# Key-distance products read from neighbouring columns, one variance for two norms, and causal sums by a column of ones

**Profiler page.** One profiled execution on the slowest core, in us unless ns is written; L12 is line 12 of the kernel. 1 busy time (PEld: TensorE's weight loads), 2 busy tenths in 40 slices (PEclk: granted clock), 3 DMA queues, 4 the chain that ended last, 5 costly groups with the idle time before them and its releaser, 6 DMA issues. The chain is left out here.

```text
span 1409.3 us, 26553 instructions
## 1 busy us (share of the span) xinstructions
PE 1241.9 (88%) x11338; PEld 797.7 (57%) x11338; DVE 902.3 (64%) x1365; ACT 833.6 (59%) x994; POOL 74.0 (5%) x41
## 2 busy tenths in 40 slices
PE   5899999999999999999999738987377689999995
PEld 2445555555555555545555424765245678888883
DVE  5345756656666566566575615446758899999982
ACT  3446766766667677666676722502034478888872
POOL 0000000000000000000000000003002101111110
PEclk9999999999999999999999958978788699999998
DMA  6327466566575764665754562430105499999981
GB/s 222 92 60 137 74 136 134 82 140 116 99 150 93 133 139 76 144 125 97 151 97 77 101 199 88 120 67 24 37 23 228 159 304 372 365 359 367 368 299 45
DMA packets 301365, 214.93 MB, mean 153 GB/s; under 512 B 233520, under 2 KB 259760, under 8 KB 301104
## 3 DMA queue, kind: packets, MB, share of 16 engines
q1 hardware_dynamic: 298944, 207.74, 56.2%
q0 software_dynamic: 2304, 5.51, 2.0%
HBM read 147.15 MB, written 12.58 MB: 113 GB/s over the span
## 5 line engine op out<-in xcount | busy, mean ns | idle before, releaser
L653 PE MATMUL x_ring<-ctx_s,wk_s 128*128 128x402 f16 x1536 | 275.6, 333 | 6.2 <-DVE ctx_s L122 2.5
L653 PE MATMUL x_ring<-wv_s,ctx_s 128*128 128x512 f16 (+1 forms) x1248 | 280.3, 379 | 0.0
L1597 DVE SCALAR_TENSOR_TENSOR e_w<-e_raw,e_w 128x2048 f16<-128x2048 f32 x90 | 204.1, 2285 | 27.9 <-ACT e_w L1593 27.9
L653 PEld LDWEIGHTS x_ring<-ctx_s,wk_s 128*128 128x128 f16 x1536 | 149.7, 98 | 124.2 <-DVE x_kT L559 4.5
L653 PEld LDWEIGHTS x_ring<-wv_s,ctx_s 128*128 128x128 f16 (+1 forms) x1248 | 123.4, 99 | 139.9
L1593 ACT ACTIVATE e_w<-e_raw 128x2048 f16<-128x2048 f32 x90 | 169.5, 1902 | 0.0
L1805 PE MATMUL e_ps<-e_outT,e_w 128*128 128x128 f16 x2880 | 165.4, 220 | 2.6 <-DVE e_w L1597 1.4
L1805 PEld LDWEIGHTS e_ps<-e_outT,e_w 128*128 128x128 f16 x2880 | 163.3, 98 | 3.3 <-DVE e_w L1597 1.6
L492 ACT ACTIVATE x_prob<-x_ps_s,x_shift 128x1608 f32<-128x1608 f32 x64 | 102.5, 1601 | 79.5 <-PE x_ps_s L653 79.5
L653 PE MATMUL x_ps_s<-x_kT,x_q_s 128*128 128x402 f16 x768 | 144.8, 338 | 3.9 <-DVE x_kT L559 3.9
L559 DVE SCALAR_TENSOR_TENSOR x_prob_s<-x_prob,x_prob_s 128x1601 f16<-128x1601 f32 x64 | 116.7, 1824 | 28.0 <-ACT x_prob_s L508 28.0
(11 more groups left out here) (249 smaller groups left out, 1188.8 us busy)
## 6 DMA issues: line engine op xcount, KB each, us to landing
e_raw<-in_w SPq DMA_DIRECT2D x90, 1024.0 KB, 7.2
ctx_raw<-in_ctxT SPq DMA_DIRECT2D x32, 804.0 KB, 5.7
x_mask_raw<-in_mask SPq DMA_DIRECT2D x16, 400.2 KB, 6.2
x_probT<-x_prob_s SPq DMA_TRANSPOSE x128, 4.5
scratch_q_rel<-p_x SPq DMA_DIRECT2D x8, 256.0 KB, 3.7
scratch_q_rel<-p_attnT SPq DMA_DIRECT2D x8, 256.0 KB, 3.8
q_rel<-scratch_q_rel SPq DMA_DIRECT2D x4, 512.0 KB, 7.3
rows<-in_bias_row POOLq DMA_DIRECT2D x1, 1536.0 KB, 11.0
```

Source lines behind the costliest of these rows:

```text
L653: last = nc.tensor.matmul(out, a(i), b(j), start=(start and n == 0), stop=(stop and n == 2))
L1597: self.nc.vector.scalar_tensor_tensor(out=self.part(n, 1), in0=self.raw[:, n % RAW], scalar=W_SCALE, in1=self.part(n, 0), op0=ALU.mult, op ...
```

**Timings so far.**

| what | value |
|---|---|
| time, median of 3 (lowest, highest) | 1410.77 us (1410.41, 1411.01) |
| profiled execution, its own time | 1411.22 us |
| profiled execution, span of the trace | 1409.3 us |
| PE busy over the span | 1241.9 us (88%) |
| DVE busy | 902.3 us (64%) |
| ACT busy | 833.6 us (59%) |
| key distances, first to last matmul | 907.99 to 929.2 us |
| barrier into self attention, first score product | 948.84 us |
| last of the four weight transfers of the low-rank stage: issued, from issue to landing | 1005.64 us, 4.8 us |
| first transpose of the low-rank stage | 1016.27 us |
| causal attention, first score product and end of the last output | 1052.63 us, 1078.93 us |

**Task.**

```python
# self attention (8 batches, 64 tokens, 16 heads of 32)
pos_emb = dist_emb[pos_l - pos_r + M - 1]
rel_q = jnp.einsum('bhld,lrd->bhlr', q, pos_emb)
rel_k = jnp.einsum('bhrd,lrd->bhlr', k, pos_emb)      # the key distances
scores = (scores + rel_q + rel_k) / sqrt(D)
...
# x enters the last part through a layer norm, and _forward norms it again
x = x + _L0_ffn_ref(_layernorm(x, axis=-1), ...)
h = x * g1 * jax.lax.rsqrt(jnp.mean(x * x, axis=-1, keepdims=True) + EPS)   # _rmsnorm(x, g1)
c = h @ w_down                                         # 512 -> 256
q, k, v = _rope(split(c @ wq), pos), _rope(split(c @ wk), pos), split(c @ wv)
...
attn = jax.nn.softmax(scores, axis=-1)                 # causal, 16 heads of 16
o = jnp.einsum('bhqk,bhkd->bhqd', attn, v)
```

**Change tried.** The tile `kp` is laid out with the key position ahead of batch and head pair, so that the 64 columns of one product are neighbours; the writes into it are then the ones with a stride (128 bytes between elements of one batch). In the low-rank stage, the mean square of a layer-normed row is taken as var / (var + eps), so that both norms come from one variance: one square root of a pair of values, `g` straight from `x2`, and `f` computed later, behind the transposes. The weight `g1` is folded into the rows of `down` by four ScalarE instructions ahead of that square root. In causal attention the values get a column of ones for each head; the output product gives the sums, and VectorE's eight `reduce_sum` and eight reciprocals give way to eight reciprocals read from PSUM.

```diff
@@ project_stage
-                                                    kp[:, i, :, :, r].rearrange("p b a -> p (b a)"),
+                                                    kp[:, i, r].rearrange("p b a -> p (b a)"),
...
                         nc.scalar.activation(
-                            kp[:, 0, :, 2 * c + j, :], kT_s[:, 0, c, :].rearrange("p (b s) -> p b s", s=S), ACT.Copy,
+                            kp[:, 0, :, :, 2 * c + j].rearrange("p s b -> p b s"), kT_s[:, 0, c, :].rearrange("p (b s) -> p b s", s=S), ACT.Copy,
...
                         nc.vector.tensor_scalar_mul(
-                            kp[:, 1, :, 2 * c + j, :], kT_s[:, 1, c, :].rearrange("p (b s) -> p b s", s=S),
+                            kp[:, 1, :, :, 2 * c + j].rearrange("p s b -> p b s"), kT_s[:, 1, c, :].rearrange("p (b s) -> p b s", s=S),
@@ attention (causal)
-                        ps[two * S:(two + 1) * S, 6 + t % 2, p * 2 * dk:(p + 1) * 2 * dk],
-                        probT[:, t, p, two * S:(two + 1) * S], vz[:, :, t, h * dk:(h + 1) * dk],
+                        ps[two * S:(two + 1) * S, 6 + t % 2, p * 2 * (dk + 1):(p + 1) * 2 * (dk + 1)],
+                        probT[:, t, p, two * S:(two + 1) * S], vz[:, :, t, h, :],
...
-        def sums(b):
-            t, two = divmod(b, 2)
-            dve.wait_ge(exp_ready, b + 1)
-            chain.link(nc.vector.reduce_sum(total[:, t, two, :], prob[:, t, :, two, :], AX.X))
-            chain.link(nc.vector.reciprocal(rtotal[:, t, two, :], total[:, t, two, :]))
-
         def outputs(t):
             dve.wait_ge(o_ps, t + 1)
-            o = ps[:, 6 + t % 2, 0:NP * 2 * dk].rearrange("p (a b d) -> p a b d", b=2, d=dk)
+            o = ps[:, 6 + t % 2, 0:NP * 2 * (dk + 1)].rearrange("p (a b d) -> p a b d", b=2, d=dk + 1)
+            for b in range(2):
+                chain.step(nc.vector.reciprocal(rtotal[:, t, b, :], o[:, :, b, dk]))
+            chain.wait()
...
         for b in range(B):
             soft(b)
-            if b >= 2:
-                sums(b - 2)
             if b >= 5 and b % 2:
                 outputs(b // 2 - 2)
-        sums(B - 2)
-        sums(B - 1)
@@ low_rank_stage
-                pe.wait_ge(w_in, 64)
+                pe.wait_ge(down_ready, NK)
...
-                norm.scalar(nc, act)
-                rms.scalar(nc, act)
+                act.wait_ge(w_in, 64)
+                for k in range(NK):
+                    nc.scalar.activation(down[:, k, :], down[:, k, :], ACT.Copy,
+                                         scale=keep["bias"][:, B_G1 + k:B_G1 + k + 1]).then_inc(down_ready, 1)
+                act.wait_ge(std_ready, 2)
+                nc.scalar.activation(root[:], std[:], ACT.Sqrt).then_inc(root_ready, 1)
...
-                    nc.scalar.activation(vz[:, two], ps[:, 6:8, :].rearrange("p a (b n) -> p (a b) n", n=L), ACT.Copy,
-                                         scale=const[:, C_PARITY + two:C_PARITY + two + 1])
+                    nc.scalar.activation(vz[:, two, :, :, 0:DL], ps[:, 6:8, :].rearrange("p a (b h n) -> p (a b) h n", h=H, n=DL),
+                                         ACT.Copy, scale=const[:, C_PARITY + two:C_PARITY + two + 1])
+
+                    nc.scalar.copy(vz[:, two, :, :, DL],
+                                   const[:, C_PARITY + two:C_PARITY + two + 1].unsqueeze(2).broadcast_to([P, NT, H]))
...
-                norm.vector(nc, dve, chain, x2, 1e-5)
-                for t in range(NT):
-                    last = nc.vector.tensor_scalar(f[:, t, :], x2[:, t, :], norm.mom[:, t, 0:1],
-                                                   norm.rstd[:, t:t + 1], ALU.subtract, ALU.mult)
...
-                rms.vector(nc, dve, chain, f, 1e-5, about_zero=True)
-                for t in range(NT):
-                    nc.vector.scalar_tensor_tensor(out=g[:, t, :], in0=f[:, t, :], scalar=rms.rstd[:, t:t + 1],
-                                                   in1=rows[:, R_G1, :], op0=ALU.mult, op1=ALU.mult).then_inc(g_ready, 1)
+                eps = 1e-5
+                for t in range(NT):
+                    chain.step(nc.vector.bn_stats(stats[:, t, :], x2[:, t, :]))
+                chain.wait()
+                for t in range(NT):
+                    chain.step(nc.vector.bn_aggr(mom[:, t, :], stats[:, t, :]))
+                chain.wait()
+                nc.vector.tensor_scalar(std[:, 0], mom[:, :, 1], 1.0 + eps, eps * eps, ALU.mult, ALU.add).then_inc(std_ready, 1)
+                nc.vector.tensor_scalar_add(std[:, 1], mom[:, :, 1], eps).then_inc(std_ready, 1)
+                dve.wait_ge(root_ready, 1)
+                chain.link(nc.vector.reciprocal(rstd[:], root[:]))
+                for t in range(NT):
+                    nc.vector.tensor_scalar(g[:, t, :], x2[:, t, :], mom[:, t, 0:1], rstd[:, 0, t:t + 1],
+                                            ALU.subtract, ALU.mult).then_inc(g_ready, 1)
                 for k in range(NK):
                     dve.wait_ge(gT_ps, k + 1)
                     nc.vector.tensor_copy(gT[:, k, :], ps[:, k, :]).then_inc(gT_ready, 1)
+                for t in range(NT):
+                    nc.vector.tensor_scalar(f[:, t, :], x2[:, t, :], mom[:, t, 0:1], rstd[:, 1, t:t + 1],
+                                            ALU.subtract, ALU.mult)
@@ build
             keep["kp"] = keep["kz"][:, B // 2:].bitcast(F16).rearrange("p b h s -> p (b h s)").rearrange(
-                "p (i b a s) -> p i b a s", i=2, b=B, a=NP)
+                "p (i s b a) -> p i s b a", i=2, b=B, a=NP)
...
-            for n, shape, dt in (("kT_s", [P, 2, NL, T], F16), ("qz", [P, 2, B, H, S], F16), ("vz", [P, 2, NT, L], F32),
+            for n, shape, dt in (("kT_s", [P, 2, NL, T], F16), ("qz", [P, 2, B, H, S], F16), ("vz", [P, 2, NT, H, DL + 1], F32),
```

More of the change, by code:

```diff
@@ L231, in _ @@
                     last.then_inc(q_ps, 1)
-BQ, BK, BV, B2Q, B2K = 0, 4, 8, 12, 16
-B_ALL = 20
+BQ, BK, BV, B2Q, B2K, B_G1 = 0, 4, 8, 12, 16, 20
+B_ALL = 24
 def iteration(p, jobs, early=(), middle=(), start=False):
@@ L774, in pe_product @@
     return last
-R_BO, R_B2V, R_B2O, R_GAMMA, R_BETA, R_G1, R_G2 = range(7)
-R_ALL = 7
+R_BO, R_B2V, R_B2O, R_GAMMA, R_BETA, R_G2 = range(6)
+R_ALL = 6
 EMB_BASE = D - S
@@ L1038, in attention @@
     probT = keep["probT"]
-    biggest, total, rtotal = (sb(n, [P, NT, 2, NP]) for n in ("biggest", "total", "rtotal"))
+    biggest, rtotal = (sb(n, [P, NT, 2, NP]) for n in ("biggest", "rtotal"))
     ps = ctx.enter_context(nc.psum_tensor(name + "_ps", [P, 8, 512], F32))
@@ L1124, in outputs @@
                     nc.vector.tensor_tensor(
-                        dst[b * S:(b + 1) * S, :, h, :], o[h * S:(h + 1) * S, :, b, :],
+                        dst[b * S:(b + 1) * S, :, h, :], o[h * S:(h + 1) * S, :, b, 0:dk],
                         rtotal[h * S:(h + 1) * S, t, b, :].unsqueeze(2).broadcast_to([S, NP, dk]),
@@ L1406, in low_rank_stage @@
                  for i in range(4)]
-        norm, rms = Norm(nc, ctx, "l_norm"), Norm(nc, ctx, "l_rms")
+        stats, mom = sb("stats", [P, NT, 6]), sb("mom", [P, NT, 2])
+        std, root, rstd = (sb(n, [P, 2, NT]) for n in ("std", "root", "rstd"))
         ps = ctx.enter_context(nc.psum_tensor("l_ps", [P, 8, 512], F32))
@@ L1413, in low_rank_stage @@
             sem, ("w_in", "dve_done", "g_ready", "gT_psum", "gT_ready", "c_psum", "c_ready", "qk_psum", "v_psum"))
-        rot_ready, rot_ps, hi_ready, lo_done = map(sem, ("rot_ready", "rot_psum", "hi_ready", "lo_done"))
+        rot_ready, rot_ps, hi_ready, lo_done, down_ready, std_ready, root_ready = map(
+            sem, ("rot_ready", "rot_psum", "hi_ready", "lo_done", "down_ready", "std_ready", "root_ready"))
         with nc.Block() as block:
@@ L2090 @@
         "bias_col": np.concatenate([columns(n) for n in ("L0_xattn_WQ_b", "L0_xattn_WK_b", "L0_xattn_WV_b",
-                                                        "L0_attn_bq", "L0_attn_bk")], axis=1),
+                                                        "L0_attn_bq", "L0_attn_bk", "L0_ffn_g1")], axis=1),
         "bias_row": np.stack([a[n] for n in ("L0_xattn_WO_b", "L0_attn_bv", "L0_attn_bo", "L0_attn_ln_gamma",
-                                            "L0_attn_ln_beta", "L0_ffn_g1", "L0_ffn_g2")]),
+                                            "L0_attn_ln_beta", "L0_ffn_g2")]),
         "w2q": a["L0_attn_Wq"], "w2k": a["L0_attn_Wk"], "w2v": a["L0_attn_Wv"], "w2o": a["L0_attn_Wo"],
```

**Effect.** The kernel now needs 1.1% less time.

| | before | changed |
|---|---|---|
| time, median (lowest, highest) | 1410.77 us (1408.17, 1411.11), 5 runs | 1393.55 us (1391.26, 1400.45), 5 runs |
| ratio, 95% interval | | 0.989 (0.9866, 0.9913) |
| span of the profiled execution | 1409.3 us | 1398.7 us |

The account below looks back on a forecast made before the run. The prediction took TensorE's key distances, bound by reading columns 128 bytes apart, to set the project stage's end. It summed 17 us less there, plus low-rank and causal gains, to 20.4 us less, 1390.4; it predicted 1391 us, range 1387 to 1398.

Parts of the forecast that it names:

- The products are bound by reading far-off columns, and will take about 5.5 us: Key distances in the project stage: 192 products at 27 ns each, about 5.5 us instead of 21.47, 16 us less.
- The rival, that weight loads keep the pace near 100 ns: Key products stay near 100 ns and strided writes cost several microseconds each: about 1415 us; no chance of its own given.
- The clock stays at 1.00 in the key products, so the value product behind them gains 2 us: Value product behind the key products: starts at full clock, about 13.7 us left of 15.70, 2 us less.
- Strided writes into the key tile cost 0.5 us: Project stage: the now strided writes into the key tile were counted as a loss of 0.5 us.
- Writes of several microseconds each: Key tile writes on ScalarE and VectorE, joined with products staying near 100 ns: about 1415 us; no separate chance given.
- The landing of the query distances comes close and costs 0.5 us: Before self attention: turned query distances land near 929 us, self attention would begin near 931; 0.5 us counted as loss.
- The low-rank stage gains 1.9 us, as ScalarE scales the weights ahead of the root: Low-rank stage: last weight lands at 1010.4 us, g ready near 1014.3 instead of 1016.2, 1.9 us less.
- Two copies of ones cost ScalarE 0.5 us: Causal attention: ScalarE's two copies of ones were counted as 0.5 us more.
- Causal attention gains 2 us though VectorE drops 5.4 us of sums: Eight sums of 0.68 us go, but the last exponential, transposes and outputs set the end: 2 us less.

**Why the prediction was right, and where a term was wrong.**

The forecast was 1391 us, within 1387 to 1398 us; 1393.55 us was measured, 17.2 us less than before. The main cause is the key-distance products. Run back to back, 192 of them took 21.3 us when each read 64 columns 128 bytes apart, and 5.6 us when it read 64 neighbours: 15.7 us less, of which 8.5 us were given back by slower writes into the same tile. With that layout changed alone, the kernel took 1395.98 us beside 1407.54 us for the kernel before.

- **The products are bound by reading far-off columns, and will take about 5.5 us.** Right, within 0.1 us. The reason was to be read in the trace before: the products ran at the same rate at a granted clock of 1.00 and of 0.50 (2.4 and 1.2 GHz), so TensorE's own speed set nothing. The rate itself was misread, as 100 ns a product from 30 or 31 matmuls counted in 3 us; such a count takes in matmuls under way at the window's edges and, in the first window, three query distances. Of the products, 40 began at clock 1.00, 110.8 ns apart, and 152 at 0.50, 111.0 ns apart. The score products, read as 27 ns each in the same way, are 29 ns apart. Other layouts showed how the time goes with the addresses: 111 ns for a product that reads single columns 128 bytes apart, 58 ns in runs of 2 (4 bytes), 30 ns in runs of 4, 29 ns in runs of 8 and for 64 neighbours. That is 1.7 to 1.8 ns for each of the 64 or 32 separate places read; from 16 places on fewer of them save no more than 1 ns. The rival, that weight loads keep the pace near 100 ns, fell with the 29 ns.
- **The clock stays at 1.00 in the key products, so the value product behind them gains 2 us.** Right: the windows show 1.00 from the first key product to the last of the value product, and it took 13.98 us instead of 15.70. Ahead of them, though, the clock fell: it was 0.51 from 908 to 912 us, right behind an idle time of TensorE of 4.48 us.
- **Strided writes into the key tile cost 0.5 us.** This is the step that failed. The keys are written in four chunks, each split into a high float16 half by ScalarE and a low one by VectorE. One write of 128 x 512 float16 took 2.69 us instead of 0.71 on ScalarE, 1.46 instead of 0.35 on VectorE. ScalarE has eight of them, two ahead of the high half of each next chunk; one chunk took it 5.35 us while TensorE delivered one in about 3.4 us. VectorE's low half waits for the high half, and TensorE's first four jobs of query distances wait for the low half, since each goes into the PSUM bank from which a chunk is read. So the key products behind them began 86.3 us after the stage's first transfer instead of 77.8. Of these 8.5 us, TensorE was idle for 5.7; 2.2 more are the same 192 matmuls of query distances taking 13.06 us instead of 10.88, part of them at the granted clock of 0.51; and 0.6 us is that they began later. In three traces with writes of 2.69 us the key products began at 85.9 to 86.3 us, in five with faster writes on ScalarE at 76.2 to 77.9. With ScalarE's writes alone put back to neighbouring elements they began at 77.7 us, although VectorE's writes stayed strided. Writes of several microseconds each had been named as a danger, but only together with products that stay at 100 ns, for 1415 us in all; their true price was 8.5 us. The stage's account closes: 15.7 and 1.7 us won, 8.5 us given back, 8.9 us less measured, where 17 were forecast. It holds to about 1 us: with its old code this stage took 118.6 us in one trace and 117.7 in another.
- **The landing of the query distances comes close and costs 0.5 us.** Not seen: in all eight traces self attention began 3.8 us after the end of the value product.
- **The low-rank stage gains 1.9 us, as ScalarE scales the weights ahead of the root.** Right. The first transpose came 1.7 us earlier after the stage's first transfer (10.44 for 12.12 us), not the 6 us or so that the removed instructions (a pass of 1.9 us, statistics of 2.5 us, a second root) suggest: ScalarE waited for the last weights until 6.4 us into the stage with the variance ready at 3.2 us. That wait sets the start: in six traces with the new code the weights were there 6.0 to 7.7 us into the stage, and the first transpose came 4.04 or 4.05 us later each time, at 10.0 to 11.7 us; in two with the old code it came at 12.12. So the gain is 0.4 to 2.1 us, by when the weights land. The stage's own length also swings with the clock: the same product of 16 matmuls took 7.1 us in some runs and 8.9 to 9.2 in others, as the granted clock rose from 0.50 to 1.00 sooner or later; with the old code in this stage it took 48.4 us once and 46.1 us once. So 1.6 us in one pair of traces is no measure of the change by itself.
- **Two copies of ones cost ScalarE 0.5 us.** Right in kind; from the start of its two value writes to the next cast it needed 2.29 instead of 2.01 us, 0.3 us more.
- **Causal attention gains 2 us though VectorE drops 5.4 us of sums.** Right: 25.0 instead of 26.7 us, and 24.3 to 25.6 us in all six traces that had the column of ones; with the key tile's layout changed alone, 26.7 us again. What was left of the removed time became waiting: VectorE stood 6.2 us before the reciprocals for the output products.
- **What was not foreseen:** self attention, which nothing touches, took 53.64 us instead of 55.35. The difference is one projection of eight matmuls, 3.67 us instead of 5.37, with a granted clock of 0.93 instead of 0.62 in the four microseconds around it. All eight traces show one of these two lengths: 55.3 us in the two with the old key layout, 53.6 us in five with another one, but 55.34 us again where the products read runs of 4 neighbouring columns, as fast as with the change, and `project_stage` was 8.4 us shorter. So this gain is not one of the layout's work but of when the clock rises; what decides that was not tried.

The total fell into the range by luck in part. The parts of the forecast summed to 20.4 us, 17 of them in a stage that gave 8.9; the stages touched and self attention together gave 13.9 us, and 1.7 of these were not foreseen. The medians differ by 17.2 us, with an interval down to 12.3. Cross attention, untouched, spreads over 10 us from trace to trace, which is enough for the remaining 3.3 us; that it is their cause was not shown. The one variance and the column of ones, without the layout, measured 3.2 to 9.7 us less, again more in the middle than the 4.3 us by which their two stages were shorter in that trace.

**What to carry to other kernels.**

A layout has two sides: before making a read contiguous, price the write that becomes strided by a row of this program, and ask what stands behind it in its engine's queue. A middle layout can have both: with runs of 4 float16 elements, products took 30 ns (29 at best) and ScalarE's writes 1.43 us instead of 2.69, and the stage was 8.4 us shorter than with the changed layout. The whole kernel then took 0.9851 of the kernel before (0.9814 to 0.9889), the changed one 0.989 (0.9866 to 0.9913). When an engine's rate is the same at half its clock, as it was here, look at its operands' addresses first. And take a rate from the first and the last start of a row of instructions, not from the count of a short window: here that is 111 ns against 100.

**What the runs showed of the hardware.**

One write of 128 x 512 float16 elements by distance between elements, median in ns, and one product of 64 columns by the run that it reads:

| distance of writes, run read | ScalarE write | VectorE write | TensorE product |
|---|---|---|---|
| writes 2 bytes apart, single columns read | 714 | 350 | 111 |
| 4 bytes, runs of 2 | 862 | 515 | 58 |
| 8 bytes, runs of 4 | 1434 | 798 | 30 |
| 16 bytes, runs of 8 | 2688 | 1456 | 29 |
| 128 bytes, 64 neighbours | 2688 | 1458 | 29 |

The cost of a write grows up to 16 bytes and is the same at 128. At 8 bytes, 512 elements touch 256 stretches of 16 bytes, at 16 bytes 512 of them: the 256 further ones cost ScalarE 1.25 us (4.9 ns each) and VectorE 0.66 us (2.6 ns each). The strided product kept its 111 ns at a granted clock of 1.00 and of 0.50. The Trainium skill, Advanced Engine Details and Errata, section SBUF Cachelines, states lines of 16 bytes and a penalty when each access goes to another line. The equal rows at 16 and 128 bytes agree. It also states that at least two hits on a line are needed to absorb the latency of the memory. Here two were not enough: two elements to a line (8 bytes apart) still cost ScalarE 1434 ns against 714, and runs of 2 columns cost a product 58 ns against 29. Four to a line were nearly enough for the product (30 ns), and left the writes at 862 and 515 ns.
